# A bias network in 512 steps: the unit's end spread over steps of its own, and the third layer done for two steps at a time

### Which function is being tuned?

```python
# sampling points from a small convolution net, bilinear sampling of xn at them
kv = _grid_sample(xn.reshape(b * GROUPS, DH, H, W), vgrid_scaled)       # 2*8 images, 8x8 points each
k = _gconv1x1(kv, kw); v = _gconv1x1(kv, vw)
# bias network, for each of 2*8 images, 1024 queries and 64 keys
pos = grid_q[:, :, None, :] - grid_kv[:, None, :, :]
bias = jnp.sign(pos) * jnp.log1p(jnp.abs(pos))
bias = jax.nn.relu(bias @ cpb_w1 + cpb_b1)      # 2 -> 128
bias = jax.nn.relu(bias @ cpb_w2 + cpb_b2)      # 128 -> 128
bias = (bias @ cpb_w3 + cpb_b3)                 # 128 -> 1
sim = jnp.einsum('bhid,bhjd->bhij', qh, kh) + bias
attn = jax.nn.softmax(sim, axis=-1)
out = jnp.einsum('bhij,bhjd->bhid', attn, vh)
# then out-projection, MLP, and the second layer's attention (not touched)
```

### What was edited?

In the bias stage each task of a unit's end gets a step of its own (`COPY_SIM` to `VALUES`, steps 1 to 11), behind the ReLUs of that step; the turns go between the two keys' second layers; the turned logits are copied out of PSUM by ScalarE; both value matmuls go into one step, and VectorE copies one of their outputs. The third layer is done in even steps only, for the two steps before, and `h2` has four slots for steps instead of two. In the first stage GpSimd's part of the sampling weights goes to VectorE, and one of VectorE's to ScalarE; the stage ends with the first store and the first load of columns, and the second load and the other stores move to the bias stage.

```diff
-                        if nh == 0:
-                            sp.wait_ge(stored_first, 9 * 16)
-                            load_columns(sp, 0)
-                            load_columns(sp, 1)
-                    sp.wait_ge(stored_rest, 27 * 16)
+                    for k in range(3):
+                        sp.wait_ge(split_ready, k + 1)
+                        store_features(sp, 0, k, stored_first)
+                    sp.wait_ge(stored_first, 9 * 16)
+                    load_columns(sp, 0)
...
-                            act.wait_ge(hat_done, k - 2)
+                            act.wait_ge(*((hat_done, i) if k % 2 == 0 else (up_done, i - 1)))
                         nc.scalar.activation(image(ring_y[k % 4], 0), image(th_y, b), ACT.Abs, bias=co("neg_iy", t, t + 1)
                                              ).then_inc(distance_done, 1)
+                        if k % 2 == 1:
+                            act.wait_ge(distance_done, k + 2)
+                            if i >= 2:
+                                act.wait_ge(weights_odd, i - 1)
+                            nc.scalar.activation(ring_p[i % 2], ring_y[k % 4], ACT.Relu, bias=1.0, scale=-1.0
+                                                 ).then_inc(up_done, 1)
...
-                        for k, ring in ((2 * i, ring_v), (2 * i + 1, ring_p)):
-                            dve.wait_ge(distance_done, k + 2)
-                            if i >= 2:
-                                dve.wait_ge(weights_even if k % 2 == 0 else weights_odd, i - 1)
-                            nc.vector.tensor_scalar(ring[i % 2], ring_y[k % 4], -1.0, 0.0, ALU.add, ALU.min
-                                                    ).then_inc(hat_done, 1)
-                        dve.wait_ge(hat_done, 2 * i + 2)
                         b, t = i // 4, 2 * (i % 4)
+                        dve.wait_ge(distance_done, 2 * i + 2)
+                        if i >= 2:
+                            dve.wait_ge(weights_even, i - 1)
+                        nc.vector.tensor_scalar(ring_v[i % 2], ring_y[2 * i % 4], -1.0, 0.0, ALU.add, ALU.min
+                                                ).then_inc(hat_done, 1)
+                        dve.wait_ge(hat_done, i + 2)
+                        dve.wait_ge(up_done, i + 1)
+                        nc.vector.scalar_tensor_tensor(out=image(wt[:, t + 1, :], b), in0=image(ring_p[i % 2], 0), scalar=-1.0,
+                                                       in1=image(hx, b), op0=ALU.mult, op1=ALU.mult).then_inc(weights_odd, 1)
                         nc.vector.tensor_tensor(image(wt[:, t, :], b), image(ring_v[i % 2], 0), image(hx, b), ALU.mult
                                                 ).then_inc(weights_even, 1)
...
-                    for i in range(4 * B):
-                        b, t = i // 4, 2 * (i % 4) + 1
-                        pool.wait_ge(hat_done, 2 * i + 3)
-                        nc.gpsimd.tensor_tensor(image(wt[:, t, :], b), image(ring_p[i % 2], 0), image(hx, b), ALU.mult
-                                                ).then_inc(weights_odd, 1)
...
-                h2 = sb(bctx, "h2", [P, 2, 2, 2, HALF])
+                h2 = sb(bctx, "h2", [P, 4, 2, 2, HALF])
...
-                TURN, TURN_BACK, VALUES = 1, 4, (6, 8)
+                COPY_SIM, TURN, MAX, SHIFT, EXP, SUM, NORM, TURN_BACK, VALUES = 1, 2, 3, 4, 5, 6, 7, 9, 11
...
-                        order += [("half", s, jb, ih) for jb in range(2) for ih in range(2)]
+                        order += [("half", s, 0, ih) for ih in range(2)]
                         if r > 0:
-                            order += {TURN: [("turn", r)], TURN_BACK: [("back", r)], VALUES[0]: [("value", r, 0)],
-                                      VALUES[1]: [("value", r, 1)]}.get(m, [])
+                            order += {TURN: [("turn", r)], TURN_BACK: [("back", r)]}.get(m, [])
+                        order += [("half", s, 1, ih) for ih in range(2)]
+                        if r > 0 and m == VALUES:
+                            order += [("value", r, ih) for ih in range(2)]
...
                 def _(sp):
+                    load_columns(sp, 1)
+                    for nh in range(1, 4):
+                        for k in range(3):
+                            store_features(sp, nh, k, stored_rest)
...
                             _, s, jb, ih = before
                             pe.wait_ge(relu_a if jb == 0 else relu_b, 2 * s + ih + 1)
...
-                                mm = nc.tensor.matmul(sim[row:row + 32, :], small[:, at:at + 32], h2[:, s % 2, jb, ih, :],
+                                mm = nc.tensor.matmul(sim[row:row + 32, :], small[:, at:at + 32], h2[:, s % 4, jb, ih, :],
...
-                    def values(r, ih):
-                        if ih == 0:
...
+                    def values(r):
+                        pe.wait_ge(pt_copied, r)
+                        wait_for_bank("value", r, 0)
+                        wait_for_bank("value", r, 1)
...
-                        nc.tensor.matmul(bank("value", r, ih)[pp * DH:(pp + 1) * DH, :],
-                                         vall[ih * J:(ih + 1) * J, n, pp * DH:(pp + 1) * DH],
-                                         pts[ih * J:(ih + 1) * J, :], start=True, stop=True).then_inc(pv_done, 1)
+                        for ih in range(2):
+                            nc.tensor.matmul(bank("value", r, ih)[pp * DH:(pp + 1) * DH, :],
+                                             vall[ih * J:(ih + 1) * J, n, pp * DH:(pp + 1) * DH],
+                                             pts[ih * J:(ih + 1) * J, :], start=True, stop=True).then_inc(pv_done, 1)
...
                         second(s, 0)
+                        if r > 0 and m == TURN:
+                            turn(r)
+                        if r > 0 and m == TURN_BACK:
+                            turn_back(r)
                         second(s, 1)
+                        if r > 0 and m == VALUES:
+                            values(r)
                         if s + 2 < ALL_STEPS:
                             first(s + 2)
-                        if m == 1:
+                        if m == 2:
                             seed(r)
-                        if s > 0:
+                        if s > 0 and m % 2 == 0:
+                            third(s - 2)
                             third(s - 1)
-                        if r > 0:
-                            if m == TURN:
-                                turn(r)
-                            if m == TURN_BACK:
-                                turn_back(r)
-                            if m in VALUES:
-                                values(r, VALUES.index(m))
+                    third(ALL_STEPS - 2)
                     third(ALL_STEPS - 1)
                     turn(UNITS)
                     turn_back(UNITS)
-                    values(UNITS, 0)
-                    values(UNITS, 1)
+                    values(UNITS)
 
...
-                        if s >= 2:
-                            act.wait_ge(l3_done, s - 1)
-                        nc.scalar.activation(h2[:, s % 2, 0, ih, :], bank("half", s, 0, ih), ACT.Relu, bias=sm("cpb_b2")
+                        if s >= 4:
+                            act.wait_ge(l3_done, s - 3)
+                        nc.scalar.activation(h2[:, s % 4, 0, ih, :], bank("half", s, 0, ih), ACT.Relu, bias=sm("cpb_b2")
...
+                    def copy_logits(r):
+                        act.wait_ge(turned, r)
+                        if r >= 2:
+                            act.wait_ge(shifted, r - 1)
+                        nc.scalar.activation(logits[:, :, :].rearrange("p a j -> p (a j)"), bank("turn", r), ACT.Copy
+                                             ).then_inc(logits_copied, 1)
...
                     hi(0, 0)
                     hi(0, 1)
                     for s in range(ALL_STEPS):
                         r, m = s // STEPS, s % STEPS
-                        if r > 0:
...
                         if s + 1 < ALL_STEPS:
                             hi(s + 1, 0)
-                        if r > 0 and m == TURN:
-                            copy_sim(r)
-                        if s + 1 < ALL_STEPS:
                             hi(s + 1, 1)
                         for ih in range(2):
                             relu(s, ih)
-                        if r > 0 and m == TURN + 1:
-                            exp(r)
+                        if r > 0:
+                            if m == COPY_SIM:
+                                copy_sim(r)
+                            if m == TURN:
+                                copy_logits(r)
+                            if m == EXP:
+                                exp(r)
+                            if m == TURN_BACK:
+                                copy_pt(r)
+                            if m == VALUES:
+                                copy_out(r)
                     copy_sim(UNITS)
+                    copy_logits(UNITS)
```

(137 more changed lines are left out.)

### What does the profiler show before the change?

The page is one execution under the profiler, slowest core; times in us unless marked ns, Lnnn a source line. Parts: engine busy times, 40 slices in busy tenths (PEclk is TensorE's granted clock), DMA queues, the critical chain, the costliest instruction groups (busy, mean ns, idle before and its releaser), DMA issues. The chain is left out here.

```text
span 3509.9 us, 51021 instructions
## 1 busy us (share of the span) xinstructions
PE 3356.8 (96%) x18742; PEld 2018.4 (58%) x18742; DVE 2520.2 (72%) x3101; ACT 2120.8 (60%) x2812; POOL 764.6 (22%) x699
## 2 busy tenths in 40 slices
PE   6799999999999999999999999999999999999999
PEld 3455555555555555555555555555488875774676
DVE  7587887878878788787887878778533344663664
ACT  4477777777777677676777777777222223551553
POOL 2222222222222222222222222222111101330232
PEclk8899999999999999999999999999999999999999
DMA  2000000000000000000000000000200001001010
GB/s 80 6 2 1 2 1 2 2 1 2 1 2 2 1 2 1 2 2 1 2 1 2 2 1 2 1 1 1 84 16 27 19 0 34 22 19 42 19 37 25
DMA packets 24948, 40.90 MB, mean 12 GB/s; under 512 B 12048, under 2 KB 16656, under 8 KB 23696
## 3 DMA queue, kind: packets, MB, share of 16 engines
q1 hardware_dynamic: 24720, 37.80, 3.7%
HBM read 20.62 MB, written 4.59 MB: 7 GB/s over the span
## 5 line engine op out<-in xcount | busy, mean ns | idle before, releaser
L753 DVE SCALAR_TENSOR_TENSOR h1l<-p,h1h 128x1024 fp32r<-128x1024 f32 x1024 | 1207.4, 1219 | 383.2 <-ACT h1h L689 383.2
L689 ACT ACTIVATE h1h<-p 128x1024 fp32r<-128x1024 f32 x1024 | 996.1, 1023 | 478.8 <-PE p L594 478.5
L813 POOL TENSOR_TENSOR xr<-col_x,col_y 128x512 bf16<-128x512 bf16 x512 | 540.3, 1055 | 1813.7 <-PE p L594 1787.5
L606 PE MATMUL ring<-h1h,w2h 128*128 128x512 f32 x2048 | 866.6, 423 | 45.7 <-ACT h L695 41.6
L608 PE MATMUL ring<-h1h,w2l 128*128 128x512 f32 x2048 | 802.2, 392 | 0.0
L607 PE MATMUL ring<-h1l,w2h 128*128 128x512 f32 x2048 | 801.4, 391 | 0.0
L761 DVE TENSOR_SCALAR h<-ring,small 128x512 f32<-128x512 f32 x1024 | 717.6, 743 | 4.6 <-PE ring L608 4.6
L695 ACT ACTIVATE h<-ring,small 128x512 f32<-128x512 f32 x1024 | 698.6, 689 | 27.2 <-PE ring L608 24.6
L606 PEld LDWEIGHTS ring<-h1h,w2h 128*128 128x128 f32 x2048 | 384.1, 188 | 541.7 <-issue 411.8
L618 PE MATMUL sim<-h,small 128*32 128x512 f32 x4096 | 545.5, 605 | 0.0
L608 PEld LDWEIGHTS ring<-h1h,w2l 128*128 128x128 f32 x2048 | 385.1, 188 | 88.7
(11 more groups left out here) (176 smaller groups left out, 2755.6 us busy)
## 6 DMA issues: line engine op xcount, KB each, us to landing
raw<-in_w SPq DMA_DIRECT2D x16, 512.0 KB, 4.5
xs<-in_x SPq DMA_DIRECT2D x4, 1024.0 KB, 9.0
qhl<-qlo SPq DMA_DIRECT2D x16, 256.0 KB, 4.0
khh<-khh SPq DMA_DIRECT2D x16, 256.0 KB, 4.5
kll<-kll SPq DMA_DIRECT2D x16, 256.0 KB, 5.1
out<-xs SPq DMA_DIRECT2D x16, 256.0 KB, 2.0
ao<-in_qkw SPq DMA_DIRECT2D x1, 2048.0 KB, 8.1
ow<-in_ow SPq DMA_DIRECT2D x1, 1024.0 KB, 14.2
```

The costliest lines, as they stand in the source:

```text
L606: nc.tensor.matmul(o, w2h[:, :], h1h[:, u, cols], start=True, stop=False)
L689: nc.scalar.activation(h1h[:, 2 * (s % 2) + jb, :], p1[:, jb, :], ACT.Relu).then_inc(hi_done, 1)
L753: nc.vector.scalar_tensor_tensor(out=h1l[:, u, :], in0=p1[:, jb, :], scalar=0.0, in1=h1h[:, u, :].bitcast(fp32), op0=ALU.max, op1=ALU.subt ...
L813: nc.gpsimd.tensor_tensor(xr[:, s % 2, :, :], col_x[:, r % 2, m, :][:, None, :].to_broadcast([P, HH // 2, WW]), col_y[:, r % 2, m, :][:, : ...
```

### How long did it take before?

| | before |
|---|---|
| median of 3 runs | 3510.62 us (3509.58 to 3511.28) |
| profiled execution | 3511.65 us, span 3509.9 us |
| granted TensorE clock, mean | 0.989 |
| PE busy | 3356.8 us (96%), 18742 matmuls |
| DVE busy | 2520.2 us (72%) |
| ACT busy | 2120.8 us (60%) |
| POOL busy | 764.6 us (22%) |
| L753, DVE, low part `h1l` | 1024 of 1219 ns |
| L689, ACT, high part `h1h` | 1024 of 1023 ns |
| L618, PE, third layer, `sim` | 545.5 us busy |

### Did it help?

The kernel now needs 1.3% more time.

The changed kernel takes 3555.66 us (median of 4 runs, 3553.40 to 3558.48) against 3510.10 us: 1.0131 times, interval 1.0113 to 1.0149, so slower by 45.6 us. The profiled execution has a span of 3556.7 us at a granted clock of 0.991.

A forecast was written before the change was run, and what follows sets the result against it. Plain steps were taken as bound by TensorE, 4.26 us each. 3510.6 us plus 43 for the units less 17 for the earlier start gave 3537, put at 3542 us for ring stalls, range 3512 to 3575; slower 0.77.

The forecast's parts named there:

- The net 43 us: Bias stage's 16 units: 2.3 us longer in each of fifteen, 8.8 us in the first, 43 us in all.
- 5 us added for ring stalls: Three-bank PSUM ring: stalls more likely lengthen the time, so the sum of 3537 us was put at 3542 us.
- Pairing makes the first layers uneven: Bias-stage steps: TensorE has 5.1 us of work from even to odd first layer, only about 3.3 from odd to even.
- Pairing saves about 0.15 us of tile change a pair: Bias-stage step pairs: one turn from the third layer's shape to the second's goes, an estimated 0.15 us.
- The one buffer of the first layer's PSUM tile sets a floor of 3.96 us between first layers: Next first layer waits for VectorE: 0.44 us to ScalarE, 1.06 to VectorE, 2.36 work, about 0.1 signal.
- A pair of 9.07 us: Two bias-stage steps with paired third layers take 9.07 us instead of 8.52, plus 8.8 us a unit.
- the 148.6 that was forecast: A unit of 32 bias-stage steps, end included, becomes 148.6 us from 146.3 us, 2.3 us longer.
- The unit's end falls from 10.0 to 3.5 us: End tasks, one a step, lose most waits; TensorE's seed, values, two turns and some ring stalls remain: 3.5 us.
- The bias stage starts 17 us earlier: Stage before no longer waits for all stores and second load: 16.1 us idle go, perhaps 1 more in its loop.
- The other side, 3358 us: Strongest other way: buffers elsewhere absorb uneven first layers, a unit about 137 us, time 3358 us; faster was given 0.17.

### Why was the prediction right?

The forecast was 3542 us, slower; measured were 3555.7 us against 3510.1 us. The kernel became slower, by 1.3%, because the third layer was paired, which leaves too little work between every second first layer and the next: TensorE has 3.3 us of it, but the next one can start only 4.01 us later, when VectorE has emptied that layer's only PSUM tile, `p1`. With the pairing alone undone in the changed kernel the time is 3410.5 us, 145 us lower; with the pairing alone put into the kernel before it is 3641.3 us, 133 us higher. Everything else in the change is a gain, 98 us measured together, and the pairing outweighs it. The outcome is thus a small difference of large terms. The forecast had a loss of 141 us for the pairing (16 units of 8.8) and gains of 98 us for the shorter ends of units and 17 us for the earlier start of the bias stage. The net 43 us that it expected of the units came out as 69 us, its largest miss; 5 us added for ring stalls, and a start that came 3 us earlier still, hid a part of it.

- *Pairing makes the first layers uneven.* Right. TensorE's work for two steps is the same but for one change of tile shape, yet it lies unevenly between two first layers: measured, they come 4.01 and 5.15 us apart in the median, 9.16 us a pair, where two steps took 8.54 us before.
- *Pairing saves about 0.15 us of tile change a pair* (an estimate given without rows). Right: two third layers in a row take 1.86 us, one alone 1.00 us. The Trainium skill, TensorEngine Tiling (Array Packing), Key Properties, says that changing the tiling mode drains TensorE; the trace agrees, with 0.14 us saved a pair, though no run separates a drain from what else the change of shape may cost. The 0.14 us is the gain that the pairing was worth.
- *The one buffer of the first layer's PSUM tile sets a floor of 3.96 us between first layers.* Right as the cause, 0.05 us short: the last term, about 0.1 us for the signal, was put without a row and measured 0.15 us. From one first layer's start, ScalarE begins 0.44 us later, VectorE 1.06 us after that, works 2.36 us, and the next first layer begins 0.15 us later: 4.01 us, while TensorE's own work there is 3.3 us (0.32 for the first layer, 2.94 for the second). With VectorE's work on `p1` halved the interval fell to 3.91 us and the time by 35 us.
- *What the prediction had not priced is a second chain close under it.* It named ring stalls only for the unit's end and as 5 us on the sum. The last of the second layer's four halves waits for a ring bank that ScalarE's ReLU frees, behind both high parts, and that alone gives 3.91 us. It is the wait that the profile lists (94.1 us), and it cost next to nothing: with that ReLU halved the interval stayed at 4.01 us and the time at 3552.2 us, and the wait moved to VectorE's low part, from 11.4 to 69.3 us. Only what shortens both chains gave much: with ScalarE's high part halved the time fell by 106 us, to 3449.7 us.
- *A pair of 9.07 us.* Sized a little low: 9.16 us, 0.05 us more in the short interval and 0.04 in the long one. Over 16 pairs that is 1.4 us a unit, most of why a unit takes 150.2 us and not the 148.6 that was forecast.
- *The unit's end falls from 10.0 to 3.5 us.* Right: 150.2 - 16 x 9.16 = 3.6 us (and 9.7 before, by the same medians). With the pairing undone a unit of 140.9 us leaves 4.3 us beyond 32 steps of 4.27 us.
- *The bias stage starts 17 us earlier.* It starts 20.2 us earlier: the 16.1 us of idle time nearly all go, and the stage before it ends 4.4 us sooner too (its last copy starts at 96.01 instead of 100.38 us).
- *The other side, 3358 us, if other buffers absorbed the unevenness.* They do not. Four slots of `h2` decouple the third layer from the second, but the wait is ahead of it, at `p1`, between one first layer and the next. The code's tiles there take all of PSUM: `p1` 8 KB a partition, the ring 6, `sim` 2. By the Trainium skill, PSUM — Partial Sum Buffer, Specifications, a partition has eight banks of 2 KiB, so there was no room for a second `p1`; no run here tried one.

### What carries over to other kernels?

Grouping work on the engine that bounds a loop keeps its sum and changes its spacing. Before grouping, take each single-buffered tile in the loop and add up its round trip; if the work in the shorter of the new intervals is less than that, the difference is lost at every turn: here a round trip of 4.01 us against 3.3 us of work cost 0.7 us to save 0.14. And when two chains end within a tenth of a microsecond of each other, the list of waits can name the wrong one: here it gave the wait that cost next to nothing 94.1 us and the binding one 11.4. Shorten each alone before believing it.

### What did the runs show of the hardware that was not expected?

In the stage before, the same VectorE subtraction took 1.75 us while a GpSimd instruction of 1.64 us ran beside it, and 0.68 us in the changed kernel, where GpSimd has no work there. The kernel before, and then the changed kernel (timeline):

```profile
76.00 1.64 POOL L504 TENSOR_TENSOR ao<-xn 128x512 f32<-128x512 f32 x1 [1.04 <-DVE xn L472]
...
76.45 1.75 DVE L450 TENSOR_TENSOR xn<-xn,ft 128x512 f32<-128x512 f32 x1
```

```profile
78.25 0.68 DVE L453 TENSOR_TENSOR xn<-xn,ft 128x512 f32<-128x512 f32 x1
```

The subtraction's end (78.20 us) is 0.56 us behind GpSimd's (77.64 us). The Trainium skill, SBUF — State Buffer, "SBUF: two separate sides", says that a VectorE instruction with two SBUF inputs and a GpSimd instruction that reads SBUF lock each other out; these rows agree, and no run here isolated it. A cast of that stage with a single input took 1.48 us beside GpSimd (L447) and 0.42 us without it (L450 of the changed kernel), so here not only instructions with two inputs were slowed.
